# Smaller filler matmuls in three waits of TensorE, in a decoder layer on eight cores

### What does this kernel compute?

```python
x = x + _L0_attn_ref(_layernorm(x, axis=-1), gamma, beta, W_qkv, W_out)
# inside _L0_attn_ref
xn = (x - mu) * jax.lax.rsqrt(var + EPS) * gamma + beta
qkv = jnp.einsum('bsd,ed->bse', xn, W_qkv)
...
scores = jnp.einsum('bqhd,bkhd->bhqk', q, k) * scale
scores = jnp.where(mask[None, None], scores, -jnp.inf)
attn = jax.nn.softmax(scores, axis=-1)
```

### What does the change do?

Two fillers of 512 columns, warm.6 and warm.7, go. Twelve fillers of 128 columns take their place: two between the mask copy (seen) and zT, five between zT and k0, five between qp and s1. All of them write the first 128 columns of bank 7. The order of all other steps is kept, and so are the other fillers.

```diff
-warm.4.0@7 slots.1.0 spow.0.0 sbase.0.0 warm.5.0@7 cfill.0.0 z.0.0 sbase.1.0 seen.0.0@0 zT.0.0@1 seentake.0.0
-sbase.2.0 warm.6.0@7 xn.0.0 k0.0.0@1 qp.0.0@0 sk1.0.0 warm.7.0@7 qtake.0.0 sstats.0.1 s1.0.0@6701 spow.0.1 sbase.0.1
+warm.4.0@7 slots.1.0 spow.0.0 sbase.0.0 warm.5.0@7 cfill.0.0 z.0.0 sbase.1.0 seen.0.0@0 warm.100.1@7 warm.101.1@7
+zT.0.0@1 seentake.0.0
+sbase.2.0 warm.102.1@7 warm.103.1@7 warm.104.1@7 warm.105.1@7 warm.106.1@7
+xn.0.0 k0.0.0@1 qp.0.0@0 sk1.0.0 warm.107.1@7 warm.108.1@7 warm.109.1@7 warm.110.1@7 warm.111.1@7
+qtake.0.0 sstats.0.1 s1.0.0@6701 spow.0.1 sbase.0.1
...
             def warm(g, i):
 
+                columns = 128 if g else 512
                 is_free(pe, "warm", i)
                 if i == 0:
                     pe.wait_ge(zeros_set, 1)
-                mm(bank("warm", i), zeros[:, 0:128], zeros[:], start=True, stop=True, skip_group_check=True)
+                mm(bank("warm", i)[:, 0:columns], zeros[:, 0:128], zeros[:, 0:columns], start=True, stop=True,
+                   skip_group_check=True)
```

### What does the profiler show before the change?

One profiled execution on the slowest core, in us unless ns is written; L12 is line 12 of the kernel. 1 busy time (PEld: TensorE's weight loads), 2 busy tenths in 40 slices (PEclk: granted clock), 3 DMA queues, 4 the chain that ended last, 5 costly groups with the idle time before them and its releaser, 6 DMA issues.

```text
span 65.7 us, 2593 instructions; the slowest of 8 cores (64.4 to 65.7 us)
## 1 busy us (share of the span) xinstructions
PE 55.7 (85%) x1054; PEld 34.0 (52%) x1054; DVE 44.0 (67%) x125; ACT 40.7 (62%) x79; POOL 34.2 (52%) x96
## 2 busy tenths in 40 slices
PE   2988997899998989989989998988997797694930
PEld 1315565377676748763754763662672453223710
DVE  4640859675572008774984987975989858999450
ACT  5782212697228790359249429429698999689910
POOL 5572189889998881404004006562527674775300
PEclk9999999999999999999999999999999999999999
DMA  0699991000000000000000000000000000000022
GB/s 0 173 137 192 271 314 41 0 0 0 10 0 15 0 0 10 0 0 0 15 0 0 10 0 0 10 0 5 0 0 10 0 0 0 0 0 0 5 77 78
DMA packets 1451, 2.25 MB, mean 34 GB/s; under 512 B 160, under 2 KB 1056, under 8 KB 1440
## 3 DMA queue, kind: packets, MB, share of 16 engines
q1 hardware_dynamic: 1440, 2.10, 12.8%
HBM read 1.84 MB, written 0.26 MB: 32 GB/s over the span
## 4 chain that ended last, share of the span: by engine, by line
PE 51%; DVE 22%; ACT 10%; issue 9%; DMA 3%; DVEq 0%; ACTq 0%
DVE c_neg L886 7%; PE psum L629 7%; PE psum L638 5%; PE psum L619 5%; PE psum L602 5%; PE psum L681 5%; PE psum L720 4%; PE psum L694 4%; ACT hidden L552 4%; DMA x_in<-in_x 3%; PE psum L791 3%; DVE hidden L971 2%; PE psum L589 2%; ACT xnT L468 2%; DVE z L872 2%
## 5 line engine op out<-in xcount | busy, mean ns | idle before, releaser
L886 DVE TENSOR_REDUCE c_neg<-psum 128x8 bf16<-128x1024 f32 x8 | 9.5, 1220 | 2.0 <-PE psum L629 2.0
L886 DVE TENSOR_REDUCE s_neg<-psum 128x8 bf16<-128x512 f32 x8 | 5.3, 684 | 7.0 <-PE psum L602 7.0
L508 ACT ACTIVATE s_exp<-psum 128x1024 f32<-128x1024 f32 x8 | 8.0, 1027 | 0.7 <-PE psum L658 0.6
L508 ACT ACTIVATE c_exp<-psum 128x1024 f32<-128x1024 f32 x8 | 7.8, 1021 | 0.7 <-PE psum L658 0.5
L703 PE MATMUL psum<-zeros 128*128 128x512 bf16 x19 | 7.0, 485 | 1.2 <-DVE zeros L816 1.2
L629 PE MATMUL psum<-c_k,c_q 32*128 32x512 f32 x32 | 4.6, 636 | 1.1 <-DVE x L909 0.8
L339 POOL TENSOR_SCALAR c_var<-c_mv 128x1 f32<-128x1 f32 x4 | 0.8, 191 | 8.8 <-DVE c_mv L858 8.8
L681 PE MATMUL psum<-c_exp,c_v 128*32 128x128 f32 x128 | 4.8, 277 | 0.5 <-ACT c_exp L508 0.5
L638 PE MATMUL psum<-c_q,c_k 32*128 32x128 f32 x128 | 4.7, 283 | 0.2
L619 PE MATMUL psum<-s_q,s_k 32*128 32x128 f32 x128 | 4.7, 283 | 0.0
L638 PEld LDWEIGHTS psum<-c_q,c_k 32*128 32x128 f32 x128 | 3.9, 186 | 1.3 <-DVE c_neg L886 1.3
(11 more groups left out here) (144 smaller groups left out, 135.2 us busy)
## 6 DMA issues: line engine op xcount, KB each, us to landing
w<-in_w_second SPq DMA_DIRECT2D x1, 896.0 KB, 7.5
c_kT<-in_ctx_t SPq DMA_DIRECT2D x1, 256.0 KB, 7.6
c_kn<-in_ctx_k SPq DMA_DIRECT2D x1, 256.0 KB, 7.8
out<-y_out SPq DMA_DIRECT2D x4, 64.0 KB, 1.6
x_in<-in_x SPq DMA_DIRECT2D x1, 192.0 KB, 3.7
w<-in_w_first SPq DMA_DIRECT2D x1, 129.0 KB, 3.0
x_in<-in_x SPq DMA_DIRECT2D x1, 64.0 KB, 2.1
```

The costliest lines, as they stand in the source:

```text
L508: nc.scalar.activation(exp[:, g % EXPS, 2 * half:2 * half + 2, :], two_banks(scores, g, half), ACT.Exp, scale=SCALE).then_inc(emptied[scor ...
L886: V.tensor_reduce(neg[:, g, 2 * half:2 * half + 2, 0:HPC], two_banks(name, g, half)[:, :, 0:HPC * width] .rearrange("p i (j k) -> p i j k" ...
```

### What were the times without the change?

| | us |
|---|---|
| time, median of 3 runs | 67.94 (67.87 to 68.05) |
| time of the profiled execution | 67.47 |
| span of its slowest core (core 3) | 65.7 |
| spans of its 8 cores | 64.4 to 65.7 |
| TensorE busy on core 3 | 55.7 (85%) |
| VectorE busy on core 3 | 44.0 (67%) |
| ScalarE busy on core 3 | 40.7 (62%) |

### Faster or slower?

Change in run time: +1.5%.

The changed kernel took 69.03 us (median of 4 runs, 68.68 to 69.05) beside 68.00 us for the kernel before (4 runs, 67.87 to 68.86): ratio 1.0154, 95% interval 1.0116 to 1.0192. It is slower by 1.5%, and the interval is clear of 1. A second set gave 68.84 us beside 67.93 us, ratio 1.0111 (1.0053 to 1.0169).

The account below looks back on a forecast made before the run. The prediction took TensorE's rate on the slowest core's chain of waits to count; its span would fall 65.7 - 65.2 = 0.5 us, so 67.94 - 0.5 = 67.4 us, range 67.0 to 68.0 us.

Parts of the forecast that it names:

- the transpose waits for z, so that the two fillers ahead of it delay nothing: First gap, ahead of z's transpose on TensorE: the two 128-column fillers fill wait, not work, so they add no time.
- the idle gap ahead of the transpose keeps core 3 at the lower clock, and filling it brings it up: Core 3's 0.26 us gap: filled, projections save 0.51 us, scores about as much; first s_neg near 7.9 us, not 8.90.
- core 3's gain would take the largest span from 65.7 to core 1's 65.2 us: Slowest core's span: of core 3's 1.0 us gain only 0.5 us reaches the metric, as core 1 is next.
- five fillers for one might outlast it at the lower clock and cost 0.2 us in two gaps: Strongest contrary case, two later gaps: fillers end after operands are ready, some 0.2 us each, 68.3 us; slower by over 0.3%: 0.14.
- the sum ends with the span: Whole kernel: the slowest core's 0.5 us span loss comes straight off the time, 67.94 to 67.4 us, with no other term.

### Why was the prediction wrong?

**The main cause of the outcome.** TensorE's program grew by ten weight loads and ten matmuls, and that brought one more instruction fetch of 16 KB, about 1.9 us behind a core's last instruction, where no work hides it. The time less the largest span rose from 1.82 us (1.76 to 1.88 in 34 executions) to 2.78 us (2.30 to 2.94 in 8), while the largest span stayed at 66.1 us. In the profiled execution the last such packet started at 67.6 us, took 1.3 us and ended at 68.9 us, 0.2 us behind the time of 68.68 us. In two more traced executions with late packets, of 68.76 and 69.05 us, the last one ended 0.2 us behind the time as well. With ten fillers of 128 columns added behind TensorE's last matmul and the gaps untouched, the packet came too, and the kernel took 68.54 us for 67.93 (ratio 1.0045, 1.0003 to 1.0088). With all twelve fillers in the gaps and 16 TensorE instructions (eight mask matmuls and their weight loads) left out about 20 us later, there was no packet, and it took 67.93 us, as before.

**That the transpose waits for z, so that the two fillers ahead of it delay nothing: right within the noise.** With them alone the kernel took 67.88 us for 67.93 (ratio 1.0009, 0.9981 to 1.0038). The transpose started 0.15 us behind the end of z, as before, and 0.20 us behind it at most, on the core whose z was ready first.

**That the idle gap ahead of the transpose keeps core 3 at the lower clock, and filling it brings it up: this step failed.** It was read from one core with a gap and one without. The same trace had a counterexample: core 5 idled 0.28 us ahead of its transpose, for 0.26 us on core 3. The transpose right behind that gap took 0.30 us there, for 0.45 us on core 3, and the four projection instructions 0.68 us. With the gap filled, cores without any idle time there still ran the four projection instructions in 1.19 us, both in the changed kernel and with those two fillers alone. The durations show the two levels, 1.2 and 2.4 GHz; when a core goes from one to the other differs between cores whose TensorE did the same work up to then: with the two fillers alone added, both core 1 and core 2 started the transpose at 4.33 us, and the projections took 1.19 us on the one and 0.71 us on the other. The Trainium skill, "TensorE: Matmul & The Clock Gate", Part 1, says the activity window is "free-running", and so doesn't start anew with a kernel. The trace agrees in this: among eight cores with one program, the same stretch ran at either level. Whether the idle time plays some part is open: 159 of 272 cores had spans over 65.25 us before, 32 of 64 after the change, 39 of 80 with the first gap filled.

**That core 3's gain would take the largest span from 65.7 to core 1's 65.2 us: this failed with it, and would have been too simple anyway.** Core 1 wasn't next: core 6 ran the projections in 1.19 us too, and had a span of 65.6 us. The largest span is the maximum of eight cores, and a late core, one with a span over 65.25 us, is nothing rare: in each of the 34 executions of before and the 8 of the changed kernel there were at least two. A change that makes late cores rarer moves the median only when it makes them rare on all eight at once. The one profiled execution also stood low: it had 65.7 us, where the median of the largest span is 66.1 us.

**That five fillers for one might outlast it at the lower clock and cost 0.2 us in two gaps: the size was too large.** Five took 0.74 us for 0.63, and from the end of z to the first s_neg it took 4.60 us on core 5 of the changed kernel for 4.57 us on core 3 before, both at the lower level: 0.03 us. The largest span didn't grow by it (66.05 us for 66.1), and with all twelve fillers in and the 16 other instructions out the ratio was 0.9993 (0.9968 to 1.0018).

**That the sum ends with the span: this step failed too, and it is the one that made the kernel slower.** The prediction added only what happens between the first and the last instruction, and took what lies outside it (67.47 - 65.7 = 1.8 us in the profiled execution) as fixed. That was where the whole 1.0 us came from. The Trainium skill, "Runtime: NRT & Kernel Launch", section "Instruction fetch mechanics", says that instructions are fetched in blocks of 16 KiB, 256 instructions, and that the cost of crossing one is "mostly hidden". The trace agrees on the size (8 instruction packets moved 0.13 MB within the span) and, as far as the profile goes, on the hiding there: both kernels have eight, their spans are alike, and TensorE was busy 85% and 86% of them. It doesn't for the ninth, behind the span.

Not settled: why only three of the eight cores have the late packet in each traced execution. An estimate would explain why three of nine executions with the fillers at the end had no more behind the span than before: a core with the packet takes about 1.9 + 1.0 - 0.2 = 2.7 us beyond its span, 0.9 us more than one without, and where only cores with spans 0.9 us below the largest have it, the time doesn't see it. No run shows it, as none of these three executions was traced. That the packet is TensorE's own is inferred: only its program changed length in all these kernels, and it is by far the longest, with 2128 instructions on the page of the profile, where the next engine has 125. Between 4 instructions more (no fetch) and 20 more (fetch) the boundary wasn't looked for.

### What carries over to other kernels?

Take the time less the largest span for each execution before and after a change: where that moved, nothing in the span explains it, and the transfers asked beyond the span's end may. Added instructions have a price by their number, not only by their place: at this program's length twenty more on TensorE cost 0.6 us in the median behind its last matmul and 1.0 us in the gaps, and four more nothing. With eight cores that go to the higher clock at moments of their own, compare shares of late cores over many executions, not two cores of one trace.

### What did the runs show that was not expected?

- One more instruction packet of 16 KB behind the last instruction took the time less the largest span from 1.82 to 2.78 us, and in all three traced executions that have it, the last such packet ended 0.2 us behind the execution's time. Eight such packets lie within the span of both kernels, whose spans are alike.
- The eleven late fillers earn their place. With ten of them left out of the kernel before, the granted clock went to 0.72 between 56 and 60 us and 0.54 after it on one core. The largest span went from 66.1 to 67.15 us and the time from 67.93 to 68.97 us.
- A core whose TensorE has no idle row ahead of the transpose can remain at the lower level through its first scores (projections 1.19 us, first s_neg at 8.73 us), while another core of the same execution ends 1.5 us earlier (64.5 for 66.0 us).
